# Both heads' local attention scores in one TensorE stage, with the two halves of the rows in turn

**Profile.** How to read it: one execution, slowest core, us unless ns; L and a number is a source line. 1 busy time by engine, 2 the same in 40 slices (tenths; PEclk the granted TensorE clock), 3 DMA queues, 4 the chain that set the end, 5 groups by cost and what they waited for, 6 DMA issues and landing times.

```text
span 913.5 us, 13824 instructions; the slowest of 8 cores (899.7 to 913.5 us)
## 1 busy us (share of the span) xinstructions
PE 776.5 (85%) x5188; PEld 518.9 (57%) x5188; DVE 566.6 (62%) x1431; ACT 398.9 (44%) x893; POOL 221.4 (24%) x280
## 2 busy tenths in 40 slices
PE   6675689999996689999988899789879995888897
PEld 3243645655674465665666446544555584456775
DVE  5988377366448878568546656655655367646553
ACT  1300145655455525646534464254523522644432
POOL 4765474053200425144100000000000220012121
PEclk9898797998778979979999999899998997999999
DMA  7950000000000000000011000100010011000000
GB/s 206 312 161 0 1 1 0 1 1 0 1 1 1 1 1 1 1 1 0 1 36 32 6 2 12 47 16 1 2 46 27 2 31 35 8 1 1 1 1 12
DMA packets 18771, 23.11 MB, mean 25 GB/s; under 512 B 4496, under 2 KB 15504, under 8 KB 18448
## 3 DMA queue, kind: packets, MB, share of 16 engines
q1 hardware_dynamic: 18704, 22.23, 8.2%
HBM read 15.47 MB, written 0.26 MB: 17 GB/s over the span
## 4 chain that ended last, share of the span: by engine, by line
PE 45%; DVE 27%; POOL 8%; ACT 6%; issue 5%; SPq 5%; DMA 2%; DVEq 1%; ACTq 0%; POOLq 0%
PE psum L478 6%; PE psum L1322 5%; DVE maxima L1180 4%; SPq L978 4%; PE psum L505 2%; PE psum L1394 2%; PE psum L486 2%; POOL rstd L433 2%; PE psum L1108 2%; DMA qk<-arena 2%; PE psum L838 2%; PE psum L1083 2%; PE psum L1356 2%; PE psum L1326 2%; PE psum L1370 1%
## 5 line engine op out<-in xcount | busy, mean ns | idle before, releaser
L478 PE MATMUL psum<-L0a_wqkv,ident 128*128 128x192 f32 x742 | 165.4, 359 | 5.3 <-DMA L0a_wqkv<-in_L0a_wqkv 5.3
L478 PEld LDWEIGHTS psum<-L0a_wqkv,ident 128*128 128x128 f32 x742 | 130.6, 206 | 29.5 <-issue 27.5
L432 POOL TENSOR_SCALAR rstd<-mv 128x2 f32<-128x2 f32 (+3 forms) x56 | 11.6, 207 | 511.1 <-DVE mv L419 318.7
L1180 DVE TENSOR_REDUCE maxima<-psum 128x4 f32<-128x1024 f32 (+1 forms) x64 | 71.8, 1151 | 39.4 <-PE psum L1058 38.0
L949 ACT ACTIVATE arena<-psum 128x512 f32<-128x512 f32 (+1 forms) x128 | 69.5, 570 | 54.1 <-PE psum L1108 53.8
L838 PE MATMUL psum<-arena,ident 128*128 128x128 f32 (+1 forms) x192 | 54.0, 447 | 25.9 <-POOL arena L771 13.9
L1465 ACT ACTIVATE arena<-psum,maxima 128x128 f32<-128x128 f32 (+1 forms) x128 | 49.2, 391 | 45.4 <-DVE maxima L1533 44.7
L1322 PE MATMUL psum<-arena 64*128 64x128 f32 (+1 forms) x256 | 58.6, 355 | 1.8 <-ACT arena L1451 1.8
L838 PEld LDWEIGHTS psum<-arena,ident 128*128 128x128 f32 x192 | 32.4, 232 | 47.1 <-issue 33.2
L433 POOL TENSOR_TENSOR rstd<-rstd,minus_half 128x2 f32<-128x2 f32 (+3 forms) x58 | 56.4, 973 | 4.8
L1493 POOL TENSOR_TENSOR arena<-arena,minus_half 128x8 f32<-128x8 f32 x32 | 53.4, 1669 | 2.7
(11 more groups left out here) (425 smaller groups left out, 1675.9 us busy)
## 6 DMA issues: line engine op xcount, KB each, us to landing
qk<-arena SPq DMA_DIRECT2D x96, 64.0 KB
L1f_w<-in_L1f_w SPq DMA_DIRECT2D x2, 2048.0 KB, 14.7
L0f_wqkv<-in_L0f_wqkv SPq DMA_DIRECT2D x2, 768.0 KB, 7.6
L3b_dec<-in_L3b_dec SPq DMA_DIRECT2D x1, 768.0 KB, 7.0
L0f_w<-in_L0f_w SPq DMA_DIRECT2D x2, 341.0 KB, 7.8
L0a_w<-in_L0a_w SPq DMA_DIRECT2D x2, 256.0 KB, 4.8
L0f_wo<-in_L0f_wo SPq DMA_DIRECT2D x2, 256.0 KB, 7.7
L2f_w<-in_L2f_w SPq DMA_DIRECT2D x2, 256.0 KB, 8.7
```

The source lines that it names most:

```text
L478: pe.matmul(bank(s, quiet[s], 192, 320), w["ident"][:], w["L0a_wqkv"][:, 0:192], start=True, stop=True, skip_group_check=True)
L1180: dve.tensor_reduce(maxima[s][:, at:at + 4].rearrange("p (i h) -> p h i", h=2), psum[s][:, first * BANK:(first + 2) * BANK].rearrange("p ( ...
```

**Timings so far.**

| what | before |
|---|---|
| time, median of 3 runs | 915.28 us (914.26 to 917.63) |
| profiled execution, its own time | 915.24 us |
| its span, slowest core | 913.5 us |
| spans of the 8 cores | 899.7 to 913.5 us |
| granted TensorE clock, mean of the cores | 0.925 to 0.945 |
| TensorE busy | 776.5 us, 85% of the span |
| VectorE busy | 566.6 us, 62% |
| ScalarE busy | 398.9 us, 44% |
| GpSimd busy | 221.4 us, 24% |

**Task.**

```python
def local_attention(q, k, v):          # 8 heads of 64, windows of 64 rows
    ...
    bk, bv = (look_around(bk), look_around(bv))     # the window before, and its own
    ...
    sim = jnp.einsum('bhwid,bhwjd->bhwij', bq, bk)
    ...
    sim = jnp.where(mask, -jnp.finfo(sim.dtype).max, sim)
    attn = jax.nn.softmax(sim, axis=-1)
    out = jnp.einsum('bhwij,bhwjd->bhwid', attn, bv)
...
x = x + o @ wo
...
x = x + _L0_ffn_ref(_layernorm(x), ...)             # two such layers in each call
```

**Modification.** The score stages of the two heads of a pair become one. In it the matmuls of the first head (rows 0 to 63) and of the second (rows 64 to 127) alternate; the band matmuls follow, and each head still has its own signal. From the second pair on the stage waits for both exponentials of the pair before. TensorE has 357 stages a slot in place of 373. The orders of all five engines are new, and so are the places of the unread matmuls, whose number goes from 149 and 222 (371) to 204 and 196 (400).

```diff
 TURNS = {
...
     "sync":
-        "0000111011000101101100011010110001011011",
+        "0000111011000111001100011100110001011011",
 }
...
 WARM = (
-    {0: 1, 11: 2, 12: 1, 13: 2, 14: 1, 15: 1, 27: 2, 46: 1, 50: 1, 68: 1, 89: 1, 91: 11, 94: 2, 105: 4,
...
+    {0: 9, 2: 6, 11: 6, 12: 4, 14: 3, 26: 3, 27: 1, 42: 3, 43: 1, 44: 1, 45: 1, 62: 2, 68: 1, 73: 1,
...
 )
...
-        LOC_TENSOR = loc_order("S0a S0b S1a S1b T0 S2a W0 S2b T1 S3a W1 S3b T2 O0 W2 T3 O1 W3 O2 O3")
+        LOC_TENSOR = loc_order("S0 S1 T0 S2 W0 T1 S3 W1 T2 O0 W2 T3 O1 W3 O2 O3")
...
-            def scores(s, pair, hh):
+            def scores(s, pair):
 
                 qT, kT = loc_buf(s)[0:2]
                 if pair > 0:
-                    pe.wait_ge(*sig("probs_made", s).next(pe))
-                elif hh == 0:
+                    pe.wait_ge(*sig("probs_made", s).next(pe, 2))
+                else:
                     pe.wait_ge(*sig("k_copied", s).next(pe))
                     pe.wait_ge(*sig("terms_ready", s).next(pe))
                     pe.wait_ge(*sig("v_copied", s).next(pe, 2))
                     quiet[s] = 3
-                at, d, r = pair * SEQ, bank(s, hh), slice(64 * hh, 64 * hh + 64)
+                at = pair * SEQ
                 for o, q0, k0, n in ((0, 0, 0, P), (P, P, 64, LOOK)):
-                    pe.matmul(d[:, o:o + n], qT[r, at + q0:at + q0 + P], kT[r, at + k0:at + k0 + n], start=o == 0, stop=False,
-                              skip_group_check=True)
-                for half in range(2):
-                    r, rows_, unit_ = quarter(hh, half)
-                    last = pe.matmul(d[rows_, 0:P + LOOK], unit_, w["band_qk"][r, half], start=False, stop=True,
-                                     skip_group_check=True)
-                last.then_inc(*sig("s_ready", s).up())
+                    for hh in range(2):
+                        r = slice(64 * hh, 64 * hh + 64)
+                        pe.matmul(bank(s, hh, n, o), qT[r, at + q0:at + q0 + P], kT[r, at + k0:at + k0 + n], start=o == 0,
+                                  stop=False, skip_group_check=True)
+                for hh in range(2):
+                    for half in range(2):
+                        r, rows_, unit_ = quarter(hh, half)
+                        last = pe.matmul(bank(s, hh)[rows_, 0:P + LOOK], unit_, w["band_qk"][r, half], start=False, stop=True,
+                                         skip_group_check=True)
+                    last.then_inc(*sig("s_ready", s).up())
```

More of the change, by code:

```diff
@@ L89 @@
     "gpsimd":
-        "01001101001010110010101010001000001111111100000000011111111100100100000000111111"
-        "1111000000000111111111000111010011010101000100111100010101010110100111",
+        "01000110011010110100101010001000001111111100000000011111111100100100000000111111"
+        "1111000000000111111111001011010101010011000101011100010101010110100111",
     "scalar":
-        "00101101010001001010000010010110000000001000101011010101110111011010111011001101"
-        "00000110100110100000111001110010101010111110011111011010100110101010100100000000"
@@ L95 @@
[L95 to L100, removed]
@@ L101 @@
-    "tensor":
[L102 to L111, removed]
@@ L112 @@
-    "vector":
[L113 to L121, removed]
+        "00110011010001010100001001001000000111000100000101101001101110111010111010110101"
@@ new lines @@
+        "00000101011100011001010011101001010010110101111011111010100110100101100100000001"
+        "00010001100101001011010101101110111010110110010110001001001000101000100101101101"
+        "11010101110111011110100101010110100000100101110010110110100000000101101000010110"
+        "01110111111111011001111010010010111010101010100111011100000100110011000000000011"
+        "10000001001110011101111111101110110111010000101110100100101011110011011100000101"
+        "01000010100000110010000001101111110111111011011011100100100100001100100011110101"
@@ new lines @@
+        "00101000000100110010010101110001111011101110111110111100100101100110101100101111",
+    "tensor":
+        "00101011001011010000011010101010001000101100101000100011000100100010010101010110"
+        "01011011011110100010011110110110101010011101000010000101010011101111011011111101"
+        "00100100001000001101010100101011010010100001010101011001101001001101011011011001"
+        "10011010110101001110010101000100101101101101011111111010001001000101000000001100"
+        "10001010101111010010110000111101010111101011101100000111100011010001101110110101"
+        "11111111100100000000101000000111001001001001001100100110010111010110111100111011"
+        "00110110001101001100001101110011111111110101000000001100001100111010101000100100"
+        "00001010111111101011110110111001101011101001001000000001100010100011010100111000"
+        "0110011010100111101101110110111011101100101001010110101010110101010101101111",
@@ new lines @@
+    "vector":
+        "00110100010011011001011100011100100001001101000101100100101100100100010110001001"
+        "10011101101110100100010011010100011110010110100101110100111000010110100100101001"
+        "01100100110010101101000110101101001010000110100110110110011110110111110000100001"
+        "11000010010001011010011110110110110111101000110100011100000110110010011010110101"
+        "00011101010101101110010110000101010011110110010000100101111101101110010110010111"
+        "10011100000000011010011011010111100000010110101111001101000010001110110010110011"
+        "10110101001011010101111001101000000001011010011110100001010110101011010101100100"
+        "01111110010011010010110100110110100010101000011010100101101101101101010101001001"
+        "01011000011000001011111011011010010100010110101110010111010110011100101010111101"
@@ L1377, in loc_tensor @@
                     if stage == "scores":
-                        scores(s, pair, hh)
+                        scores(s, pair)
                     elif stage == "turn":
```

**After the run.** Change in run time: -1.5%.

| what | before | after |
|---|---|---|
| time, median of 4 runs each | 916.45 us (914.26 to 918.86) | 901.88 us (900.79 to 904.00) |
| profiled execution, its own time | 915.24 us | 900.79 us |
| its span, slowest core | 913.5 us | 899.0 us |
| TensorE busy | 776.5 us | 751.1 us |
| TensorE not busy (span less busy) | 137.0 us | 147.9 us |

The ratio is 0.9846, 95% interval 0.9813 to 0.9878: the change made the kernel faster by about 1.5%, 14.6 us between the medians. The time is 1.1 us under the forecast of 903.

What follows compares the result with a forecast made beforehand. The prediction took TensorE to bound local attention: 915 less 23 for overlapped score matmuls, plus 4 for unread matmuls and 6 for the later wait, gave 902, stated as 903 us because VectorE takes over part of the chain; range 888 to 915.

Steps and rivals of the forecast that it cites:

- TensorE bounds local attention, so time taken off it shows: Local attention: TensorE is busy 132.06 of 138 us in one stretch, with some 46 us of score matmuls on the chain.
- The halves of the rows run side by side: Score matmuls, line 1322: two heads together take little more than one, so at most 29 of 58.6 us leave TensorE.
- That the matmuls alternate is what brings it: Score stages: alternating the two row halves, as line 1058 does, was to make them overlap; four more matmuls there add 0.22 us.
- The gain on the path is 23 us: Score matmuls on the chain: 46 of their 58.6 us lie there, and half of that, 23 us, was to go.
- Given back: 4 us by unread matmuls and 6 by the later wait, 10 in all: Costs: 29 more unread matmuls, a third on the chain, 4 us; scores waiting for both heads' exponentials, 6 us.
- The unread matmuls only cost: Unread matmuls, 371 to 400: counted only as added TensorE time, 13 us, of which 4 us on the chain.
- The way to the other side: At 32 score stages TensorE idles about 0.7 us, 22 in all; with 13 of unread matmuls, 927 us; slower given 0.11.

**Why the prediction was right in its sum, and where its steps missed.**

The main cause: two heads of a pair, one in each half of the rows, now stand in one TensorE stage, and their matmuls run side by side, as the band matmuls, which add the mask, now stand behind both heads' scores and no longer between them. With the matmuls of the first head all put ahead of the second's, and nothing else undone, the kernel took 929.73 us in place of 901.88: that is 27.9 us for the overlap. The rest of the change (merged stages, later waits, new orders, 29 more of the matmuls whose result nobody reads, the unread ones) is a loss: that same kernel is 15.7 us slower than the one before, at 914.02 us beside it (8 to 22 us by the interval). The difference of the two is 12.2 us, near the 14.6 us between the medians of before and after (916.45 and 901.88).

- *TensorE bounds local attention, so time taken off it shows.* Right. From the first to the last score matmul the slowest core took 323.0 us before, 304.0 after, and 333.9 with the heads in sequence (over all cores 309.1 to 322.8, 294.4 to 304.0 and 323.6 to 333.9). From the heads in sequence to the changed kernel TensorE's busy time falls by 32.3 us (783.4 to 751.1) and the span by 28.9.
- *The halves of the rows run side by side, as matmuls of 48 rows each do elsewhere in the kernel; about 29 us leave TensorE.* Right for the score matmuls: 58.6 to 30.0 us. The Trainium skill, "TensorEngine Tiling (Array Packing)", section "Key Properties", says that different tiles can execute loads and matmuls in parallel; by that rule, the trace agrees, eight score instructions in 0.82 us where four took 0.81.
- *That the matmuls alternate is what brings it.* This step missed. With both score matmuls of the first head ahead of the second's, and the four band matmuls behind them, the kernel took 902.73 us, and eight score instructions 0.83 us. What undoes the overlap is the first head's band matmuls standing between the two heads' scores: the kernel with the heads in sequence differs from this one in nothing but that and the place of the first head's signal, and took 27.0 us more. The prediction's own evidence mixed the two cases: at line 1108 of the kernel before, whose 159 ns a matmul it took for one half alone, four matmuls take 0.40 us where the stages of two heads follow one another, and two take 0.39 where one stands alone. Band matmuls are of another shape (64 rows by 64 columns, the scores 64 by 128) and of another type (bf16, the scores f32). In the kernel before, a matmul behind a bf16 one of 128 by 128 starts after 0.06 us if it has the same shape, be it bf16 or f32, and after 0.15 if it is bf16 of 64 by 128: shape and not type holds the next one up. The same section of the Trainium skill says that a change of tiling mode drains TensorE; with that the trace agrees. That this is what keeps the heads apart is argued, as the number of matmuls between the heads was not tried by itself.
- *The gain on the path is 23 us.* Too small: 27.9. The term left out the band matmuls, which fell from 22.7 to 11.5 us, as four of them together take 0.33 us where two took 0.32. From the heads in sequence to the changed kernel scores and bands together hold TensorE 40.8 us less (82.3 to 41.5), of which 27.9 us came on the time. What each of the two is worth on the time was not measured.
- *Given back: 4 us by unread matmuls and 6 by the later wait, 10 in all.* Too small: 15.7. By the profiled executions (913.5 us before, 927.9 with the heads in sequence) TensorE is busy 6.9 us more, of which the unread matmuls are 6.0 (165.4 to 171.4), and not busy 7.5 us more (137.0 to 144.5). By place, on the slowest cores, 10.9 us lie between the first and the last score matmul and 4.6 ahead of the first. This last part, where only orders and unread matmuls changed, was in no term.
- *The unread matmuls only cost.* This missed most. With the 371 of before at their old places the changed kernel took 943.47 us, 41.6 more than with the 400 new ones, at a mean granted clock near 0.91 in place of 0.94. Behind local attention, where 34.5 of these us lie, 16.2 are longer busy time of unread matmuls, as more of them stand there, and 15.6 are idle time of TensorE; how much is due to the clock stays open. With none at all, by the median span of cores 0 to 3 of one chip, the kernel before took 961.8 to 964.3 us (once 990.9) and the changed one 944.7 to 953.3. So they aren't the source of the gain, but with the old places the change would have been a loss of 29 us against the 914.02 us of before.

The two terms that were too small, by 4.9 and 5.7 us, nearly cancel, and so the forecast, 903 us, came within 1.1 us of the time: that closeness is luck. That the halves of the rows run side by side is not. The way to the other side that the prediction named, TensorE standing idle at each stage until the second head's exponentials are done, shows as 6.0 us (idle just before the score matmuls 1.8 to 7.8 us; all time that TensorE was not busy rose by 10.9) and not as 22.

It stays open which part of the 15.7 us is the later wait, which the merged stage and which the orders, as the overlap alone under the old orders wasn't tried.

**What to carry to other kernels.**

Where TensorE bounds a stretch, put matmuls that use different halves of the rows next to one another, with no matmul of another shape between them; the order among them was worth nothing here. Look whether the small matmuls beside them (masks, biases) can be gathered likewise: they halved too. After any change of order, place the unread matmuls anew before judging it: with old places this gain of 1.5% showed as a loss of 3.3%.

**What the runs showed of the hardware.**

The records show matmuls of the second row half starting ahead of an earlier one of the first: in the program first head, first head, second head, second head, the first matmuls of both heads start together (141.6 us both), and the stage takes 0.83 us as against 0.82 with alternating ones. Four 64 by 64 band matmuls, two in each row half, take 0.33 us, and two in one row half take 0.32.

Behind a bf16 matmul of 128 by 128 that has 128 columns, at the full clock, one of the same shape starts after 0.06 us, be it bf16 or f32, and a bf16 one of 64 by 128 after 0.15 us (kernel before, 486 and 520 us): here a change of shape costs time and a change of type alone does not.

The granted clock went with the places of the unread matmuls: with them moved back to their old places it was 0.93 behind local attention in place of 0.96, and that stretch took 34.5 us more, 16.2 of them in unread matmuls, as 277 and not 251 stood there. Without any, on cores 0 to 3, the changed kernel was granted 0.800 in its profiled execution, the kernel before 0.785, and the one with the heads in sequence, which gives TensorE more work, 0.769 to 0.777 in its shortest.
